# Attention with packed diagonal tiles and a reordered prologue, and another split of the x quantisation

## The edit

It has three parts.

1. Packed diagonal tiles: in each pair the second and the fourth diagonal key tile (384 and 128 queries) share one step of 512 columns, so a pair has 4s + 3 steps in place of 4s + 4. The matmuls have the same sizes and number; there are 64 exponentials fewer.
2. The prologue: the first four x tiles are loaded at once, two of them into the buffer `ot`; ScalarE evacuates the first transposes (x tiles 0 to 3, all query and key/value weights) and the query projections of sets 0 and 1; the attention of the first four pairs in set 0 starts when they alone are projected, with a bound of its own (G1, G2, G3 in two groups); the value bias is spread by three small matmuls (VB) and not through memory; weights of the query projection are cast and transposed between the steps. In sets 0 and 1, four buffers hold the unscaled pairs in place of two, with `ot` as the other two, and two hold the reciprocals.
3. The split of x: XQ has the 15 even tiles, quantised in the attention part; the 15 odd ones from 3 on are quantised in the feed-forward part, where there were 10.

```diff
-NU = 2
-XQ = [t for t in range(2, 32) if t % 3 != 1]
+NU = 4
+XQ = [t for t in range(2, 32) if t % 2 == 0]
...
+def uslot(n):
+    return n % 4 if n < 8 else n % 2
+def u_before(n):
+    return n - 4 if n < 10 else n - 2
...
+def heads(s, g):
+    return range(4 * g, 4 * g + 4) if s == 0 else range(8)
+def on_scalar(j):
+    return j[0] == "WQ" or (j[0] == "NT" and j[1] < 4) or (j[0] == "QP" and j[1] < 2) or (j[0] == "OP" and j[1] >= 28)
+def first_step(s):
+    return 8 * s * (2 * s + 1)
+def pair_end(n):
+    return first_step(n // 8) + (n % 8 + 1) * (4 * (n // 8) + 3)
+def key_tiles(s, k):
+    if k <= 4 * s:
+        return [(k, 0, 512, 0)]
+    if k == 4 * s + 1:
+        return [(k, 128, 384, 128), (k + 2, 384, 128, 0)]
+    return [(k, 256, 256, 256)]
+def first_col(s, k):
+    return 256 if k == 4 * s + 2 else 0
...
-    steps = [(s, w, k) for s in range(NS) for w in range(8) for k in range(4 * (s + 1))]
+    steps = [(s, w, k) for s in range(NS) for w in range(8) for k in range(4 * s + 3)]
...
-    sp += [("x", 0), ("x", 1), ("lnrep",), ("w", 0), ("w", 1), ("w", 2), ("w", 3),
-           ("x", 2), ("x", 3)]
-    ve += [("st", 0), ("st", 1), ("ap", 0), ("ap", 1)]
-    ac += [("A", 0), ("A", 1)]
-    first = [("NT", 0), ("NT", 1), ("WQ", 0), ("WQ", 1), ("NT", 2), ("NT", 3)]
-    first += [("WQ", i) for i in range(2, 9)]
-    for j in first:
+    sp += [("x", 0), ("x", 1), ("x", 2), ("x", 3), ("lng",), ("w", 0), ("lnb",), ("w", 1),
+           ("w", 2), ("w", 3)]
+    ve += [("st", 0), ("st", 1), ("ap", 0), ("ap", 1), ("st", 2), ("st", 3), ("ap", 2),
+           ("ap", 3), ("wc", 0), ("br", 0), ("bk",), ("wc", 1), ("br", 1)]
+    ac += [("A", 0), ("A", 1), ("ev", 0), ("ev", 1), ("A", 2), ("A", 3), ("ev", 2), ("ev", 3),
+           ("ev", 4), ("ev", 5), ("R", 0)]
+    sp += [("w", 4), ("w", 5)]
+    for j in [("NT", i) for i in range(4)] + [("WQ", 0), ("WQ", 1)]:
         n = add_job(j)
...
+    urgent = [("K", 0), ("VB",), ("WQ", 2), ("QP", 0, 0), ("WQ", 3), ("QP", 0, 1), ("WQ", 4), ("QP", 0, 2),
+              ("WQ", 5), ("QP", 0, 3), ("WQ", 6), ("G1", 0, 0), ("QP", 0, 4), ("G2", 0, 0),
+              ("WQ", 7), ("G3", 0, 0), ("QP", 0, 5), ("V", 0), ("WQ", 8), ("QP", 0, 6),
+              ("QP", 0, 7), ("NT", 4), ("G1", 0, 1), ("NT", 5), ("G2", 0, 1), ("NT", 6),
+              ("G3", 0, 1), ("NT", 7)]
...
+        def xslot(t):
+            return ot[:, t % 2, :] if t in (2, 3) else x_t[:, t % 2, :]
+        def ubuf(n):
+            if uslot(n) < 2:
+                return U[:, uslot(n), :, :]
+            return ot[:, uslot(n) - 2, :].rearrange("p (a b) -> p a b", b=512)
...
             def load_x(t):
-                if t >= 2:
-                    sp.wait_ge(ap_ve, t - 1)
-                sp.dma_start(out=x_t[:, t % 2, :], in_=x_d[sl(t), :]).then_inc(d_x[t % 2], 16)
+                if t >= 4:
+                    sp.wait_ge(ap_ve, t - 3 if t < 6 else t - 1)
+                b = t if t < 4 else t % 2
+                sp.dma_start(out=xslot(t), in_=x_d[sl(t), :]).then_inc(d_x[b], 16)
...
+            def evac_ac(n):
+                job = jobs[n]
+                bank = bgp[:, n % 2, :]
+                tr = bank.bitcast(BF16).rearrange("p (a b) -> p a b", b=128)
+                ac.wait_ge(bg_pe, n + 1)
+                if job[0] == "NT":
+                    ac.activation(xnlT[:, :, sl(job[1])], tr, AF.Copy).then_inc(bg_ac, 1)
+                elif job[0] == "QP":
+                    d = job[2]
+                    ac.wait_ge(br_ve, d + 2)
+                    ac.activation(sqb[:, d, :], bank, AF.Square, bias=bq[:, d:d + 1])
+                    ac.activation(QT[:, job[1], d, :], bank, AF.Identity,
+                                  bias=bq[:, d:d + 1]).then_inc(bg_ac, 1)
+                elif job[1] == 0:
+                    ac.activation(w_qkT[:, :, 1024:1152].rearrange("p a (h d) -> p a h d", d=64),
+                                  tr[:, :, 0:64].unsqueeze(2).broadcast_to([128, 8, 2, 64]), AF.Copy)
+                    ac.activation(w_vT[:], tr[:, :, 64:128], AF.Copy).then_inc(bg_ac, 1)
+                else:
+                    ac.activation(w_qkT[:, :, sl(job[1] - 1)], tr, AF.Copy).then_inc(bg_ac, 1)
...
             def exponential(e):
                 s, w, k = steps[e]
-                j0 = 128 * max(k - 4 * s, 0)
+                j0 = first_col(s, k)
                 simp = ps_a if e % 2 == 0 else ps_b
-                if w == 0 and k == 0:
-                    ac.wait_ge(nb_ve, s + 1)
+                if k == 0 and (w == 0 or e == 12):
+                    ac.wait_ge(nb_ve, guards.index((s, w // 4)) + 1)
                 ac.wait_ge(qk_pe, e + 1)
                 if e >= NB:
                     ac.wait_ge(pv_pe, e - NB + 1)
                 ac.activation(expb[:, e % NB, :, j0:512], simp[:, :, j0:512], AF.Exp,
                               bias=nbias[:, s % 2, w:w + 1]).then_inc(ex_ac, 1)
...
+                elif kind == "VB":
+                    pe.wait_ge(bv_ve, 1)
+                    pe.wait_ge(c_po, NPO)
+                    dvp = U[64:128, 0, 1, 0:96].bitcast(BF16).rearrange("p (a b) -> p a b", b=64)
+                    for a in range(3):
+                        r = pe.matmul(bank[:, 0:64], onesb[64:128, :], dvp[:, a, :],
+                                      start=(a == 0), stop=(a == 2), skip_group_check=True)
+                    r.then_inc(bg_pe, 1)
...
             def qk(e):
                 s, w, k = steps[e]
-                j = max(k - 4 * s, 0)
-                diag = k >= 4 * s
                 simp = ps_a if e % 2 == 0 else ps_b
-                if w == 0 and k == 0:
-                    pe.wait_ge(bg_ve, job_of[("G1", s)] + 1)
+                if k == 0 and (w == 0 or e == 12):
+                    evacuated(pe, job_of[("G1", s, w // 4)])
                 if e >= 2:
                     pe.wait_ge(ex_ac, e - 1)
-                for h in range(2):
-                    r = pe.matmul(simp[:, h, 128 * j:512], KT2[64 * h:64 * h + 64, sl(k)],
-                                  QT[64 * h:64 * h + 64, s % 2, w, 128 * j:512],
-                                  start=True, stop=not diag, skip_group_check=True)
-                if diag:
-                    for a in range(2):
-                        for h in range(2):
-                            hb = sl(h, 64)
-                            c0 = 128 * j + 64 * a
-                            r = pe.matmul(simp[:, h, c0:c0 + 64], (mask0, mask1)[a][hb, :],
-                                          identb[hb, hb], start=False, stop=True,
-                                          skip_group_check=True)
+                for tile, q0, nq, c0 in key_tiles(s, k):
+                    diag = tile >= 4 * s
+                    for h in range(2):
+                        r = pe.matmul(simp[:, h, c0:c0 + nq], KT2[64 * h:64 * h + 64, sl(tile)],
+                                      QT[64 * h:64 * h + 64, s % 2, w, q0:q0 + nq],
+                                      start=True, stop=not diag, skip_group_check=True)
+                    if diag:
+                        for a in range(2):
+                            for h in range(2):
+                                hb, cm = sl(h, 64), c0 + 64 * a
+                                r = pe.matmul(simp[:, h, cm:cm + 64], (mask0, mask1)[a][hb, :],
+                                              identb[hb, hb], start=False, stop=True,
+                                              skip_group_check=True)
                 r.then_inc(qk_pe, 1)
             def pv(e):
                 s, w, k = steps[e]
                 n = s * 8 + w
-                kvmax = 4 * (s + 1)
-                j0 = 128 * max(k - 4 * s, 0)
                 pe.wait_ge(ex_ac, e + 1)
+                if w == 0 and k == 0:
+                    evacuated(pe, job_of[("V", s)])
                 if k == 0 and n > 0:
                     pe.wait_ge(cp_ve, n)
-                pe.matmul(ao0[:, j0:512], VhX[:, k, 0:128], expb[:, e % NB, 0, j0:512],
-                          start=(k == 0), stop=(k == kvmax - 1), skip_group_check=True)
-                pe.matmul(ao1[:, j0:512], VhX[:, k, 64:192], expb[:, e % NB, 1, j0:512],
-                          start=(k == 0), stop=(k == kvmax - 1),
-                          skip_group_check=True).then_inc(pv_pe, 1)
+                last = k == 4 * s + 2
+                for tile, q0, nq, c0 in key_tiles(s, k):
+                    for h, ao in ((0, ao0), (1, ao1)):
+                        r = pe.matmul(ao[:, q0:q0 + nq], VhX[:, tile, 64 * h:64 * h + 128],
+                                      expb[:, e % NB, h, c0:c0 + nq],
+                                      start=(k == 0), stop=last, skip_group_check=True)
+                r.then_inc(pv_pe, 1)
```

More of the change, by code:

```diff
@@ L34, in sl, with rbslot, rb_before, uses @@
     return slice(i * n, (i + 1) * n)
+def uslot(n):
+    return n % 4 if n < 8 else n % 2
+def u_before(n):
+    return n - 4 if n < 10 else n - 2
+def rbslot(n):
+    return n % 2 if n < 8 else 0
```

(99 more changed lines are left out.)

335 lines of the change are left out of this document (165 added, 170 removed).

## What the kernel has to compute

```python
xn = layernorm(x)                                   # no gain
# s: attention on xn
y = layernorm(xn, ln_g, ln_b)
q = y @ w_q.T; k, v = split(y @ w_kv.T)             # 16 heads of q, one k, one v
q = q * (scale * sqrt(scale)); k = k * sqrt(scale)  # scale = 1/8
attn = softmax(where(causal, q @ k.T, -max))
s = layernorm((attn @ v) @ w_out.T, lno_g, lno_b)
# g: feed-forward on xn, Q = fp4 quantise and dequantise in blocks of 16 along the last dimension
h = silu(Q(xn) @ Q(w_gate).T) * (Q(xn) @ Q(w_up).T) # 2816 wide
g = silu(Q(h) @ Q(w_down).T)
out = x + s * g                                     # [8, 4096, 1024]
```

## The kernel as it stood

| | us |
|---|---|
| median of 3 runs | 2376.64 |
| lowest, highest | 2376.01, 2610.79 |
| profiled execution | 2376.23 |
| its span (slowest core, core 3) | 2374.4 |
| spans of the 8 cores | 2346.9 to 2374.4 |
| TensorE (PE) busy | 2214.1 (93%) |
| VectorE (DVE) busy | 2086.2 (88%) |
| ScalarE (ACT) busy | 1509.3 (64%) |

### One profiled run, no edit

How to read it: one execution, slowest core, us unless ns; L and a number is a source line. 1 busy time by engine, 2 the same in 40 slices (tenths; PEclk the granted TensorE clock), 3 DMA queues, 4 the chain that set the end, 5 groups by cost and what they waited for, 6 DMA issues and landing times.

```text
span 2374.4 us, 41469 instructions; the slowest of 8 cores (2346.9 to 2374.4 us)
## 1 busy us (share of the span) xinstructions
PE 2214.1 (93%) x12680; PEld 911.4 (38%) x12680; DVE 2086.2 (88%) x2616; ACT 1509.3 (64%) x1833; POOL 5.3 (0%) x24
## 2 busy tenths in 40 slices
PE   3778999999999999999998897999999999999997
PEld 2333333333333333333322223444444444444443
DVE  6678999989999999998999947988888988988887
ACT  0436789888999999998998983333333333333332
POOL 0000000000000000000000000000000000000000
PEclk9889999999999999999999998999999999999999
DMA  7432332323332222235223335333433343343332
GB/s 180 135 87 51 73 83 89 94 69 94 94 83 75 95 77 86 78 95 172 85 84 89 90 121 158 87 78 87 88 79 95 87 87 89 98 90 82 87 78 78
DMA packets 228419, 221.37 MB, mean 93 GB/s; under 512 B 170480, under 2 KB 171504, under 8 KB 226928
## 3 DMA queue, kind: packets, MB, share of 16 engines
q1 hardware_dynamic: 227760, 218.69, 34.9%
q10 hardware_dynamic: 448, 0.03, 0.0%
HBM read 138.45 MB, written 48.50 MB: 79 GB/s over the span
## 4 chain that ended last, share of the span: by engine, by line
PE 65%; DVE 12%; issue 9%; DMA 8%; ACT 4%; SPq 1%; DVEq 0%; POOL 0%; ACTq 0%; POOLq 0%
PE ps_o L1745 11%; PE ps_o L1695 9%; PE ps_o L1635 7%; PE ps_o L1697 6%; PE ps_a L1674 5%; PE ps_b L1674 4%; PE ps_a L1718 4%; PE ps_a L1721 4%; PE ps_b L1718 4%; PE ps_b L1721 4%; DMA rb<-rr_s 3%; ACT expb L1463 3%; PE ps_o L1718 3%; PE ps_o L1721 3%; DMA rr_s<-rr 2%
## 5 line engine op out<-in xcount | busy, mean ns | idle before, releaser
L1463 ACT ACTIVATE expb<-ps_a,nbias 128x1024 bf16<-128x1024 f32 x576 | 619.5, 1076 | 94.9 <-PE ps_o L1697 38.1
L1463 ACT ACTIVATE expb<-ps_b,nbias 128x1024 bf16<-128x1024 f32 (+1 forms) x576 | 592.0, 1028 | 40.3 <-PE ps_b L1674 22.2
L1695 PE MATMUL ps_o<-expb,VhX 128*128 128x512 bf16 (+3 forms) x1152 | 430.0, 374 | 25.2 <-DVE U L1111 22.6
L1697 PE MATMUL ps_o<-expb,VhX 128*128 128x512 bf16 (+3 forms) x1152 | 418.8, 366 | 0.0
L1745 PE MATMUL ps_o<-wd_sb,hqT 128*128 128x512 bf16 x1364 | 299.4, 379 | 0.1
L1674 PE MATMUL ps_a<-QT,KT 64*128 64x512 bf16 (+1 forms) x1152 | 219.7, 376 | 24.1 <-ACT expb L1463 15.1
L1674 PE MATMUL ps_b<-QT,KT 64*128 64x512 bf16 (+2 forms) x1152 | 212.8, 364 | 19.0 <-ACT expb L1463 12.0
L1718 PE MATMUL ps_b<-wg_sb,xqF 128*128 128x512 bf16 x512 | 195.4, 382 | 10.1 <-ACT hu L1504 10.1
L1695 PEld LDWEIGHTS ps_o<-expb,VhX 128*128 128x128 bf16 x1152 | 111.1, 96 | 233.2 <-issue 207.6
L1721 PE MATMUL ps_b<-wu_sb,xqF 128*128 128x512 bf16 x512 | 195.3, 381 | 0.0
L1718 PE MATMUL ps_a<-wg_sb,xqF 128*128 128x512 bf16 x512 | 194.0, 379 | 0.1
(11 more groups left out here) (142 smaller groups left out, 3275.5 us busy)
## 6 DMA issues: line engine op xcount, KB each, us to landing
x_t<-L_attn_x SPq DMA_DIRECT2D x32, 512.0 KB, 5.7
rb<-rr_s SPq DMA_DIRECT2D x128, 128.0 KB, 4.0
xr<-L_attn_x SPq DMA_DIRECT2D x31, 512.0 KB, 4.4
out<-g_sb SPq DMA_DIRECT2D x31, 512.0 KB, 3.1
qv<-L_ffn_w_gate SPq DMA_DIRECT2D x22, 512.0 KB, 4.0
qv<-L_ffn_w_up SPq DMA_DIRECT2D x22, 512.0 KB, 5.2
qv<-L_attn_x SPq DMA_DIRECT2D x22, 512.0 KB, 4.9
s_s<-st_s SPq DMA_DIRECT2D x32, 256.0 KB, 3.2
```

Of the source, the lines that this page charges most:

```text
L1463: ac.activation(expb[:, e % NB, :, j0:512], simp[:, :, j0:512], AF.Exp, bias=nbias[:, s % 2, w:w + 1]).then_inc(ex_ac, 1)
L1695: pe.matmul(ao0[:, j0:512], VhX[:, k, 0:128], expb[:, e % NB, 0, j0:512], start=(k == 0), stop=(k == kvmax - 1), skip_group_check=True)
L1697: pe.matmul(ao1[:, j0:512], VhX[:, k, 64:192], expb[:, e % NB, 1, j0:512], start=(k == 0), stop=(k == kvmax - 1), skip_group_check=True).t ...
```

## Expected

The prediction took TensorE to be near its bound in both attention and feed-forward, so mainly its idle time could be regained: 2376.6 - 28 - 16 - 8 + 6 = about 2330 us, range 2302 to 2356.

## Timing with the edit

New time over old: 0.9721, so faster.

The changed kernel took 2311.7 us (median of 4 runs, 2308.62 the lowest), the kernel before 2377.45 us beside it. The ratio is 0.9721, with a 95% interval of 0.9699 to 0.9743: about 66 us less. One of the four runs of each kernel was a slow one (2426.51 and 2610.79 us); it is in the median and not in the ratio. The forecast time was 18 us too high, inside its range.

What follows compares the result with a forecast made beforehand.

Steps and rivals of the forecast that it cites:

- Prologue and set 0, 28 us forecast: Up to 240 us: of TensorE's 76 idle us, about 28 come back through the reordered loads, evacuations, first heads and buffers.
- The rest of attention, 16 us forecast: From 240 to 1420 us: shorter ScalarE and VectorE work returns only 16 of TensorE's 58 idle us, TensorE being 95% busy.
- ScalarE's saved 17 us: Attention: two shorter exponentials (910 and 473 ns) become one of 1124, saving ScalarE 0.26 us in each of 64 pairs.
- Its matmul work stays the same: TensorE: the change leaves its matmul work as it was, so the forecast counted only idle time coming back.
- VectorE relieved by 40 us in attention: Attention: VectorE loses five x quantisations at about 8 us each, beside a TensorE that is 95% busy.
- Start of the feed-forward part, 8 us forecast by earlier weights: After 1420 us: VectorE's quantising ends earlier, gate and up weights load earlier, about 8 of TensorE's 12 idle us return.
- Steady feed-forward part, 6 us lost by forecast: Feed-forward tiles: with one x in two, VectorE's work and waits balance full TensorE with nothing to spare; 6 us lost.
- VectorE was put at 53.3 us in a pair of tiles: Feed-forward part: VectorE needs about 53.3 of 57.1 us per pair, plus some 4 us waiting for ScalarE's magnitudes.

## Looking back

### Why the prediction was right, and where its terms were off

The direction and the range held: 2330 us was forecast, 2311.7 us measured, ratio 0.9721 (0.9699 to 0.9743). The main cause of the gain is the reordered prologue: put alone into the kernel before it gave 2341.6 us where the kernel before took 2375.1, that is 33.5 of the 69 us that the whole change gave on that chip (by the ratio 29 us, interval 16 to 43). That kernel also has the smaller edits of the change that are in none of its three parts.

The second cause is a number in the ordering model that lets VectorE scale a pair of heads later; put back alone, it cost 15.7 us (2321.9 against 2306.2 on one chip). On another chip, moved alone in the kernel before, it gave a ratio of 0.9874 (0.9836 to 0.9912), as much as the prologue's 0.9877 (0.982 to 0.9934), so which of the two is larger outside the changed kernel is not settled. Packing and the split of x, each put back alone, cost about 5 us each (2316.8 and 2316.4 against 2311.7). These four sizes, from different chips, make 59 us; the rest was not separated.

A set below is 512 queries with all heads, from 0 to 7; times of sets are means of the 8 cores in a profiled execution.

- **Prologue and set 0, 28 us forecast: right in kind.** The first exponential starts at 57.5 us and not at 78.1, and set 0 takes 64.1 us and not 78.4: 35 us together. In the forecast's own terms, TensorE's idle time up to 240 us, 23 us came back on core 3 (76 idle before, 53 after). Which piece of the prologue carries this (the loads at once, the evacuations on ScalarE, the first heads ahead, the four buffers) was not separated.
- **The rest of attention, 16 us forecast: half of the 32 us measured, and for a missing reason.** The step that failed is the one that priced only packing and five x quantisations there. The reciprocals of a pair go through memory before VectorE scales the pair. With the scaling placed 9 us after the reciprocal in the planned order, VectorE often reached it before the reciprocals were back from memory: on core 3, 39.6 us of such waits in 17 places in sets 2 to 7, 16.3 us in 4 places after. Its order is fixed, and the trace of the kernel before with packing alone shows one such wait travelling: VectorE 4.41 us for the reciprocals, ScalarE 3.92 us for statistics that stand behind the scaling on VectorE, TensorE 3.29 us for the exponential behind that. The place at 12 us is worth the 15.7 us above. Set 4 shows it best: 168 to 173 us in all six traces with the late place, 177 to 192 us in all five with the early one. Moving the number redraws the whole order, and that the waits are its whole effect is not shown: in the changed kernel with 20 x tiles quantised in attention they were 4.2 us on core 3, and attention was no shorter. The Trainium skill (DMA: Bandwidth & Descriptors, Rules for kernel authors) says to issue a DMA early and wait on its semaphore late. The traces agree: with the wait placed later it fell as above. The last leg of the round trip, from memory over the partitions, landed after 4.0 us in the median and 9.4 us at the longest.
- **Packing: the forecast was right that ScalarE's saved 17 us would be mostly hidden.** With the packed exponential done in two activations, which gives ScalarE the 17 us back, the kernel took 2309.3 us: no loss. With four steps again it took 2316.8 us, attention 6 us longer. In the kernel before, packing alone gave 12 us (2363.0 us), after a loss of 15 us in set 4 by the order that the model drew up for it.
- **"Its matmul work stays the same" was true of the matmuls and not of TensorE's busy time**, which fell from 1279.9 to 1255.0 us up to the end of attention on core 3. So of core 3's 72 us, 47 are idle time and 25 busy time, and the forecast, which counted idle time alone, put the second at nothing. The mean over the cores whose matmuls are recorded in full is 1279 us before, 1267 with packing alone, 1271 with the prologue alone, 1279 with the later scaling alone and 1252 with the whole change. Why the same matmuls take less was not separated.
- **VectorE relieved by 40 us in attention: worth nothing there, as far as the traces show.** With 20 x tiles quantised in attention again and the rest of the change kept, attention ended at 1336.2 us and not at 1337.2.
- **Start of the feed-forward part, 8 us forecast by earlier weights: missed.** Before, the 12 us idle after 1420 us were not a wait for weights. A store of an attention output, issued behind a 3520 KB load of down weights, landed 15.1 us after its issue. VectorE waited 8.9 us for the buffer that it frees, ScalarE up to 13.8 us for VectorE, and TensorE 10.1 us for ScalarE's evacuation. Core 3, waits from 1414 to 1500 us (total us, times, longest), and the store in the chain that ended last:

```profile
ACT hu L1516 <- DVE hg L1275: 18.1, 4, 13.8
...
PE ps_b L1718 <- ACT hu L1504: 10.1, 1, 10.1
DVE st_s L1102 <- DMA s_s<-st_s: 8.9, 1, 8.9
```

```profile
1449.89 15.12 DMA s_s<-st_s
```

  The change issues that store ahead of the load, an edit that the forecast did not speak of. VectorE no longer waits for it on any core, and TensorE's wait is 3.7 us (1342 to 1428 us):

```profile
PE ps_b L1849 <- ACT hu L1617: 3.7, 1, 3.7
```

  Still, from the end of attention to the start of the fourth tile it took 105.0 us before and 104.7 after; with the prologue and this edit but 20 x tiles quantised in attention it took 103.1. The new split matters there for another reason: with 20 tiles in the shortened attention part, quantising ended 2 us before attention, TensorE waited 10.2 us for the up weights, and the kernel took 2316.4 us, its feed-forward part 7.9 us longer. So the split protected a gain rather than making one.
- **Steady feed-forward part, 6 us lost by forecast: right.** From the fourth to the last tile it took 804.2 us, 799.5 before (mean of the cores). VectorE was put at 53.3 us in a pair of tiles and was busy for 52.4. (The forecast read 23.5 us for one tile where the row has 23.75; nothing hangs on it.) VectorE is at the edge, as forecast. The chain of waits in the kernel before, 1514 to 2314 us, and in the changed one, 1442 to 2242 us, core 3:

```profile
by line: PE ps_o L1745 30.7%; PE ps_a L1721 10.8%; PE ps_a L1718 10.8%; PE ps_b L1718 10.4%; PE ps_b L1721 10.4%; PE ps_o L1718 7.8%; PE ps_o L1721 7.8%; issue 4.3%; ACT hu L1516 1.2%; DVE hg L1275 1.0%; DVE hg L1243 1.0%; DVE hu L1291 0.8%
```

```profile
by line: issue 33.0%; DVE hg L1344 10.2%; DVE hg L1376 10.2%; ACT hu L1629 9.0%; DVE hu L1392 8.0%; DVE hm L1349 7.8%; DVE hq L1399 3.5%; PE ps_o L1876 3.4%; DVE hm L1366 3.3%; DVE hg L1387 2.6%; DMA hqT<-hq 1.3%; DVE hm L1355 1.2%; DVE xm 
```

So the total came near by some luck: attention gave 23 us more than forecast, and the 8 us at the start of the feed-forward part did not come.

### What to carry to other kernels

When a change comes with a regenerated order of work, read the constants of the model that draws it up: one assumed latency, 9 or 12 us, was worth 16 us here, more than the packing that gave the change its name (5 us when taken out, 12 us when put in alone). On an engine with a fixed order, place the consumer of a round trip through memory by the slow landings, not by the median one (only two places were run here, 9 and about 12 us). Work taken off a busy engine is worth something where somebody waits for that engine's last result (here the weights behind the last quantisation), and may be worth nothing in between. When a wait is found, follow it back more than one step: the wait of TensorE for ScalarE at the start of the feed-forward part began with a store behind a large load.

### What the runs showed of the hardware that was not expected

The kernel before took 2374.6, 2375.1 and 2403.0 us on three chips (medians). On the last, with the later scaling alone, the stretch up to the first exponential, the same work and mostly loads, took 81.4 us and not 78.1, and the feed-forward part the same 959.0 us. With the changed prologue that stretch took 58.2 us there and 57.5 elsewhere, so where this chip loses its time is not shown. With the early place of the scaling in the changed kernel attention ended at 1374.8 us there and at 1349.9 us on another chip (means of the cores), but the ratio to the kernel before is the same, 0.9782 and 0.9783. Times of two chips are compared by such ratios only.

Exponentials of 1024, 768, 512 and 256 elements took 1124, 910, 691 and 473 ns, so about 0.25 us of each does not depend on its size; yet 64 of them more, in a ScalarE over 90% busy, cost nothing that could be measured.
